# Routing tile by tile into own row regions per expert, with the shared experts' second product behind the routed loop

## The chip, the cores and the metric

One core of one Trainium2 chip runs the kernel. The metric is device time in microseconds (us). The core has five engines that each run their own list of instructions in order and meet only at semaphores: TensorE (PE, matrix products; PEld is its weight load), VectorE (DVE), ScalarE (ACT), GpSimd (POOL) and SyncE (SP, which here only issues DMAs). ACT and POOL issue DMAs too. PE writes its products into eight PSUM banks; everything else that an engine reads or writes lies in SBUF; DRAM is reached by DMA alone.

## The reference

For 8 sequences of 128 tokens (T = 8 token tiles of 128 rows, D = 256), the reference computes a cross attention and then a mixture of experts, both as residuals:

```
h   = x + softmax(mask(LN(x) @ mem.T / sqrt(D))) @ mem        # mask per sequence
hn  = LN(h)
aff = sigmoid(hn @ wa);  top 2 of 16 experts, shares normalised to sum 1
expert_e(v) = (gelu(v @ g_e + gb_e) * (v @ w1_e + b1_e)) @ w2_e + b2_e     # D=256 -> F=128 -> D=256
out = h + hn + sum of 2 shared experts(hn) + sum over the 2 chosen of share * expert(hn)
```

LN has no learned scale. All of it is float32.

## The kernel before

**Attention (tiles 0 to 7).** SP loads x and mem in three groups, then the small weights. DVE makes mean and variance of a tile and centres it, POOL raises the variance to -0.5 two tiles at a time (`inverse_deviation`, L333), PE turns tile and memory (L405, L409), ACT copies them out of PSUM (L690), PE makes scores (L419) and adds the mask (L422), DVE takes the maximum (L833), ACT the exponential (L694), PE turns and reads out (L438, L472), DVE adds to x (L890) and makes the second moments (L805). The eight tiles go through every step one behind the other.

**Routing.** POOL makes 1/sqrt(variance) (L339), ACT and DVE normalise alternate tiles (L720, L908), PE turns them (L491), multiplies by `wa` (L503), and DVE finds the two largest logits (L920, L924). Only when all eight tiles are there does DVE compute, for all tiles at once, how many tokens each expert has, where its tiles of 128 slots begin and which slot each token gets (L939 to L993, ranks by PE at L520), and the expert of each of NT = 31 slot tiles (L1011). 31 tiles are enough whatever the routing is; unused slots hold a token number past the end, so their result rows are dropped. Then POOL scatters the rows into `slots_dram` by 16 indirect DMAs (L375, one for each token tile and choice), which SP has cleared before (L283, 31 x 128 rows of 258 words). SP waits for all 16 and then reads slot tiles (L296), twelve ahead.

**Shared experts.** Meanwhile PE makes gate and up of the two shared experts (L530, L579, L540), turns the combine table (L511), makes their second product (L562), adds the biases of all experts weighted by the shares (L570), and DVE adds it to the residual (L1027). `stay_warm` products (L444) fill PE in some waits.

**Routed loop (31 slot tiles).** PE, in order for step s: turn slot tile s (L640), gate and up of tile s-1 (L653, L661), second product of tile s-2 (L671). ACT copies the turned tile (L763), applies Gelu (L770) and multiplies the result by the share that travelled with the slot row (L778). DVE copies the expert's gate and up weights, whose number is only known on the chip, into a ring of three (L1036), and multiplies gate and up (L1045). POOL scatters the 128 result rows into `results_dram` (L382), through a ring of eight.

**End.** When all results are written, SP and ACT read them back (L256, four DMAs of 256 KB each), DVE adds both choices to the residual (L1068, 16 additions), SP writes out.

The listing has the line numbers of the profile.

## Time and profile before

| | us |
|---|---|
| median of 3 runs (lowest, highest) | 130.44 (130.27, 131.21) |
| the profiled execution, its own time | 129.63 |
| its span, first to last instruction | 127.9 |
| busy in the span: PE / PEld / DVE / ACT / POOL | 104.8 / 87.2 / 60.3 / 56.3 / 63.5 |
| mean granted TensorE clock, share of full speed | 0.924 |

Busy time is summed over the span and hides that the stages differ. A row of the timeline gives the start and length of an instruction, or of several merged (x2, x4); successive instructions of one engine overlap a little, so the distance of two starts is what an instruction costs in a row of many. In brackets stands how long the engine was idle before and what released it.

### The profile page before, as it was taken

How to read it: one execution, taken by the hardware profiler on the slowest of the kernel's cores; microseconds unless marked ns; L12 is line 12 of the kernel's file. 1: busy time of each engine (PE TensorE's matmuls, PEld its weight loads, DVE VectorE, ACT ScalarE, POOL GpSimd, SP SyncE). 2: the span in 40 equal slices, each digit the busy share in tenths (PEclk: the TensorE clock that was granted, in tenths of full speed). 3: DMA queues.
4: the chain of work that ended last, by engine and by line, in shares of the span. 5: the costliest groups of instructions: out<-in, count | busy, mean ns of one | idle time of the engine just before them, and what ended most of it. 6: DMA issues, size and time to landing. Idle time of an engine off the chain costs nothing.

```text
span 127.9 us, 2339 instructions
## 1 busy us (share of the span) xinstructions
PE 104.8 (82%) x666; PEld 87.2 (68%) x666; DVE 60.3 (47%) x218; ACT 56.3 (44%) x154; POOL 63.5 (50%) x93
## 2 busy tenths in 40 slices
PE   6999989989899999990999999999999999600000
PEld 6987766888344488780899999999999999400000
DVE  0696588967892013272054444444444444100772
ACT  4148853787602130000356666666666666500000
POOL 3447502589138787860006666666666666740000
PEclk9999999999999999995599999999999999995555
DMA  3899999999999992324942544545553200006975
GB/s 119 272 325 277 345 317 333 221 311 319 320 319 348 326 347 100 124 83 131 276 131 68 158 114 141 160 149 169 155 164 102 82 0 3 0 0 207 344 266 170
DMA packets 28506, 24.93 MB, mean 195 GB/s; under 512 B 2833, under 2 KB 27469, under 8 KB 28494
## 3 DMA queue, kind: packets, MB, share of 16 engines
q1 hardware_dynamic: 25150, 19.52, 52.7%
q0 software_dynamic: 2256, 4.22, 9.9%
q10 hardware_dynamic: 1088, 1.05, 2.5%
q8 instruction: 5, 0.08, 0.3%
q14 instruction: 7, 0.06, 0.2%
HBM read 15.42 MB, written 11.32 MB: 209 GB/s over the span
## 4 chain that ended last, share of the span: by engine, by line
PE 35%; issue 22%; POOL 22%; DMA 8%; DVE 6%; ACT 3%; ACTq 1%; POOLq 1%; DVEq 0%
POOL results_dram L382 19%; DMA xm_t<-results_dram 6%; PE bank L562 5%; PE bank L540 5%; PE bank L444 4%; PE bank L530 3%; PE bank L570 3%; PE bank L419 3%; POOL rstd L339 2%; PE bank L405 2%; DMA results_dram<-r_out,slots_in 2%; DVE stats L805 2%; PE bank L409 1%; PE bank L653 1%; PE bank L640 1%
## 5 line engine op out<-in xcount | busy, mean ns | idle before, releaser
L382 POOL DMA_INDIRECT results_dram<-r_out,slots_in x31 | 30.6, 986 | 26.1 <-issue 16.3
L1045 DVE SCALAR_TENSOR_TENSOR r_yt<-bank,w_now,r_gated 128x128 f32<-128x128 f32 x31 | 10.9, 351 | 29.2 <-PE bank L661 29.2
L778 ACT ACTIVATE r_out<-bank,slots_in 128x256 f32<-128x256 f32 x31 | 14.7, 474 | 15.7 <-PE bank L671 15.7
L375 POOL DMA_INDIRECT slots_dram<-rows,slot x16 | 15.6, 978 | 8.9 <-issue 4.6
L653 PE MATMUL bank<-slots_t,w_now 128*128 128x128 f32 x124 | 19.5, 281 | 0.0
L661 PE MATMUL bank<-slots_t,w_now 128*128 128x128 f32 x124 | 19.4, 280 | 0.0
L671 PE MATMUL bank<-w_d,r_yt 128*128 x62 | 18.6, 382 | 0.1
L763 ACT COPY slots_t<-bank 128x256 f32<-128x256 f32 x31 | 11.3, 365 | 15.5 <-PE bank L640 15.4
L653 PEld LDWEIGHTS bank<-slots_t,w_now 128*128 128x128 f32 x124 | 16.8, 196 | 0.4 <-ACT slots_t L763 0.4
L661 PEld LDWEIGHTS bank<-slots_t,w_now 128*128 128x128 f32 x124 | 16.8, 197 | 0.0
L640 PE MATMUL bank<-ident,slots_in 128*128 128x128 f32 x62 | 12.4, 287 | 2.9 <-issue 2.9
L1036 DVE COPY w_now<-w_gu 128x514 f32 x31 | 13.0, 421 | 2.4 <-issue 2.1
L640 PEld LDWEIGHTS bank<-ident,slots_in 128*128 128x128 f32 x62 | 8.9, 148 | 6.1 <-issue 3.1
L770 ACT ACTIVATE r_gated<-bank,w_now 128x128 f32<-128x128 f32 x31 | 11.4, 368 | 0.9 <-PE bank L653 0.8
L1068 DVE TENSOR_TENSOR acc<-xm_t,acc 128x256 f32<-128x256 f32 x16 | 5.7, 419 | 9.8 <-DMA xm_t<-results_dram 9.8
L671 PEld LDWEIGHTS bank<-w_d,r_yt 128*128 128x128 f32 x62 | 9.4, 192 | 0.5 <-issue 0.5
L337 POOL TENSOR_SCALAR var_eps<-mean_var 128x2 f32<-128x2 f32 x8 | 1.8, 220 | 13.2 <-DVE mean_var L811 13.1
L444 PE MATMUL bank<-zeros 128*128 128x128 f32 x40 | 7.4, 351 | 1.1 <-DVE zeros L825 1.1
L444 PEld LDWEIGHTS bank<-zeros 128*128 128x128 f32 x40 | 6.5, 251 | 1.5 <-DVE zeros L825 1.1
L1021 DVE SCALAR_TENSOR_TENSOR y_t<-bank,bias_t,gated 128x512 f32<-128x512 f32 x4 | 2.9, 740 | 9.5 <-PE bank L562 9.5
L540 PE MATMUL bank<-hn_t,wu 128*128 128x512 f32 x16 | 7.2, 592 | 0.0
L562 PE MATMUL bank<-wd,y_t 128*128 128x256 f32 x32 | 7.1, 379 | 0.0
(106 smaller groups left out, 159.8 us busy)
## 6 DMA issues: line engine op xcount, KB each, us to landing
slots_dram<-empty SPq DMA_DIRECT2D x1, 3999.0 KB, 17.1
slots_in<-slots_dram SPq DMA_DIRECT2D x31, 129.0 KB, 2.1
w_gu<-in_L_ffn_rg_dram SPq DMA_DIRECT2D x8, 256.0 KB, 5.4
w_gu<-in_L_ffn_rw_dram SPq DMA_DIRECT2D x8, 256.0 KB, 5.5
w_d<-in_L_ffn_rw_dram SPq DMA_DIRECT2D x4, 512.0 KB, 5.6
xm_t<-results_dram ACTq DMA_DIRECT2D x4, 256.0 KB, 5.8
xm_t<-results_dram SPq DMA_DIRECT2D x4, 256.0 KB, 5.4
out_dram<-acc SPq DMA_DIRECT2D x8, 128.0 KB, 2.3
```

The lines of the kernel that those rows point to most:

```text
L375: pool.indirect_dma_start(out=slots_dram[:, :], out_offset=bass.IndirectOffsetOnAxis(ap=slot[:, k, t:t + 1], axis=0), in_=rows[:, k, t, :] ...
L382: pool.indirect_dma_start(out=results_dram[:, :], out_offset=bass.IndirectOffsetOnAxis(ap=slots_in[:, c % SLOT_RING, :].bitcast(U32)[:, D: ...
L444: pe.matmul(bank[b][:, 0:P], zeros[:, :], zeros[:, :], start=True, stop=True)
L540: mm = pe.matmul(bank[UP_BANK[e][h]][:, :], wu[:, e, c, :], hn_t[:, c, h * HALF:(h + 1) * HALF], start=(c == 0), stop=(c == KC - 1))
L562: mm = pe.matmul(down_place(t), y_t[:, q, r * P:(r + 1) * P], wd[:, e, :], start=(e == 0 and t % 2 == 0), stop=False, skip_group_check=True)
L640: mm = pe.transpose(bank[c % 2][:, k * P:(k + 1) * P], slots_in[:, c % SLOT_RING, k * P:(k + 1) * P], ident[:, :])
L653: mm = pe.matmul(bank[2 + c % 2][:, 0:P], w_now[:, c % WEIGHT_RING, k * F:(k + 1) * F], slots_t[:, c % 2, k, :], start=(k == 0), stop=(k = ...
L661: mm = pe.matmul(bank[4 + c % 2][:, 0:P], w_now[:, c % WEIGHT_RING, (KC + k) * F:(KC + k + 1) * F], slots_t[:, c % 2, k, :], start=(k == 0 ...
L671: pe.matmul(bank[6 + c % 2][:, 0:D], r_yt[:, c % 2, :], w_d[:, bass.ds(expert[c], 1), :], start=True, stop=True).then_inc(r_down_made, 1)
L770: act.activation(r_gated[:, c % 2, :], bank[2 + c % 2][:, 0:P], ACT.Gelu, bias=w_now[:, c % WEIGHT_RING, GU:GU + 1]).then_inc(r_gelu_made, 1)
L778: act.mul(r_out[:, c % OUT_RING, :], bank[6 + c % 2][:, 0:D], slots_in[:, c % SLOT_RING, D + 1:D + 2]).then_inc(r_out_copied, 1)
L1036: dve.tensor_copy(w_now[:, c % WEIGHT_RING, :], w_gu[:, bass.ds(expert[c], 1), :].rearrange("p o m -> p (o m)")).then_inc(w_now_made, 1)
```

## The change

- **Own regions.** `slots_dram` gives each of 16 experts a region of N = 1024 rows. A token's slot is its expert's base plus the number of earlier tokens of that expert, so a token tile can be scattered as soon as it is routed. The base is laid into the PSUM bank of the counts by one product (`bases`), and `ranks(t)` and `count(t)` add up as the tiles come. The first 128 rows of each region are cleared (16 x 64 descriptors of two rows, from a tile of 64 partitions). A row carries 256 values, twice its token's number and its eight ranked experts (265 words). The share no longer travels with it.
- **Tile by tile.** Attention, second norm, logits, choice, slot and scatter of one tile run among those of the others, in an order written out by hand for PE, ACT, DVE and POOL. Logits come from h itself, not the normalised tile, with the mean of each column of `wa` taken off; the factor 1/sqrt(variance) is applied to the two best values later. POOL's second deviations come in three groups, (0,1), (2,3,4) and (5,6,7), standing in its list between the scatters.
- **31 slot tiles again**: 16 first tiles, one for each expert, whose weights are used in place, and 15 extra tiles, whose expert and first row are found by `tables`, spread over the first seven steps of the loop on DVE; their weights (770 wide now, with the second product's) are copied. For each tile DVE finds the destinations (`find_dest`). Shares are made in steps 7 to 12.
- **Shared experts.** Gate and up stay ahead of the loop; turning the combine table, second product and biases now follow it on PE. ACT issues the loads of mem. SP loads routed weights by pairs, the last three pairs among the reads of slot tiles. hn is added to the residual by DVE in steps 8 to 15 (POOL did it before). Results are read back tile by tile, both choices of a token together, and the share is applied as they are added.

```diff
-    NT = K * T + E - 1
+    XT = K * T - 1
+    NT = E + XT
...
+            first_rows = slots_dram.rearrange("(e r) d -> e (r d)", e=E)[:, 0:P * ROW]
+            sp.dma_start(first_rows.rearrange("e (p m) -> p e m", p=P // 2),
+                         empty[:, :].rearrange("p (o m) -> p o m", o=1).broadcast_to([P // 2, E, 2 * ROW])
+                         ).then_inc(slots_cleared, 16)
...
+            load_pair(3)
+            sp.wait_ge(slots_sent[T - 4], 16 * K)
+            load_pair(4)
...
+            for t in range(T):
+                sp.wait_ge(slots_sent[t], 16 * K)
+            read_first(0, 6)
+            load_pair(5)
+            read_first(6, 10)
+            load_pair(6)
+            read_first(10, E)
+            load_pair(7)
+
+            sp.wait_ge(extras_made, 2)
+            first_row = loaded(SP, extra_row[0:1, :], (E - 1) * N + N - P)
...
+            def send_rows(t):
+                pool.wait_ge(slot_made, t + 1)
+                pool.wait_ge(hn_made, t + 1)
+                for k in range(K):
+                    pool.indirect_dma_start(
+                        out=slots_dram[:, :], out_offset=bass.IndirectOffsetOnAxis(ap=slot[:, t, k:k + 1], axis=0),
+                        in_=rows[:, t, :], in_offset=None).then_inc(slots_sent[t], 16)
...
+            second_deviations(0)
+            pool.wait_ge(rows_token_made, 1)
+            pool.wait_ge(slots_cleared, 16)
+            send_rows(0)
+            send_rows(1)
+            second_deviations(1)
+            send_rows(2)
+            send_rows(3)
+            send_rows(4)
+            second_deviations(2)
+            send_rows(5)
+            send_rows(6)
+            send_rows(7)
...
+            read_out(7)
+            shared_gate(0, 0)
+            turn_h(6)
+            ranks(5)
+            shared_gate(0, 1)
+            logits(6)
+            shared_up(0, 0)
+            turn_h(7)
+            ranks(6)
+            shared_up(0, 1)
+            logits(7)
+            turn_hn(2)
+            pe.wait_ge(h_made, T)
+            shared_gate(1, 0)
+            ranks(7)
+            count(T - 1).then_inc(ranks_made, 1)
+            turn_hn(3)
+            shared_gate(1, 1)
...
+            pe.wait_ge(combine_made, 1)
+            pe.wait_ge(slots_copied, NT)
+            pe.wait_ge(r_yt_made, NT)
+            pe.wait_ge(r_gelu_made, NT)
+            for t in range(T):
+                mm = pe.transpose(bank[COMBINE_BANK[t // 4]][0:EA, (t % 4) * P:(t % 4 + 1) * P], combine[:, t, :],
+                                  ident[:, :])
+            mm.then_inc(combine_turned, 1)
+            shared_down(0)
+            shared_down(1)
...
+            normalise(4)
+            copy_h(5)
+            copy_hn(0)
+            copy_probs(7)
+            copy_hn(1)
+            copy_h(6)
+            normalise(5)
+            normalise(6)
+            copy_h(7)
+            normalise(7)
+            copy_hn(2)
+            copy_hn(3)
...
+            def choose(t):
+                dve.wait_ge(logits_made, t + 1)
+                dve.max(best[:, t, :], bank[HN_BANK][:, LOGIT:LOGIT + E]).then_inc(best_made, 1)
...
+            def place(t):
+                dve.wait_ge(ranks_made, t + 1)
+                dve.tensor_tensor(slot_part[:, t, :, :], chosen[:, t, :, :],
...
+            add_readout(7)
+            second_moments(7)
+            choose(5)
+            second_shift(2)
+            place(5)
+            choose(6)
+            place(6)
+            choose(7)
...
             for c in range(NT):
+                find_dest(c)
                 multiply(c)
-                if c + 2 < NT:
-                    copy_weights(c + 2)
+                if c < 7:
+                    tables(c)
+                elif c <= 12:
+                    gates(c)
+                if c == 12:
+                    dve.wait_ge(extras_made, 2)
+                    expert = loaded(DVE, extra_expert[0:1, :], E - 1)
+                if 0 <= c + 2 - E < XT:
+                    copy_weights(c + 2 - E)
+                if 8 <= c < 16:
+                    add_hn(c - 8)
...
+            add_shared(0)
+            add_shared(1)
+            add_shared(2)
+            add_shared(3)
+            add_picked(0)
+            add_shared(4)
+            add_shared(5)
+            add_picked(1)
+            add_picked(2)
+            add_shared(6)
+            add_shared(7)
+            for t in range(3, T):
+                add_picked(t)
```

## Rows read from the trace of the kernel before

**Rows 1.** The page's chain that ended last: shares of the span by engine.

```profile
PE 35%; issue 22%; POOL 22%; DMA 8%; DVE 6%; ACT 3%; ACTq 1%; POOLq 1%; DVEq 0%
```

**Rows 2.** Busy time by window, 66 to 108 us: length, engines PE, PEld, DVE, ACT, POOL, clock, DMA.

```profile
66.00:108.00 42.00, 42.00 (x328) 39.29 (x328) 18.66 (x54) 28.14 (x84) 26.59 (x27) 1.00 0.38 111
```

**Rows 3.** Timeline of PE in the routed loop: start us, length us, instruction.

```profile
85.47 0.38 PE L640 MATMUL bank<-ident,slots_in 128*128 128x128 f32 x2
...
87.02 0.38 PE L640 MATMUL bank<-ident,slots_in 128*128 128x128 f32 x2
...
109.55 1.40 PE L671 MATMUL bank<-w_d,r_yt 128*128 x4
```

**Rows 4.** Timeline of POOL: a deviation, scatters into slots, last sends of results.

```profile
25.09 0.69 POOL L339 TENSOR_TENSOR rstd<-var_eps,power 128x2 f32<-128x2 f32 x1
...
36.78 1.22 POOL L375 DMA_INDIRECT slots_dram<-rows,slot  x1 [4.34 <-DVE slot L993]
38.31 0.96 POOL L375 DMA_INDIRECT slots_dram<-rows,slot  x1 [0.30 <-issue]
...
56.04 0.96 POOL L375 DMA_INDIRECT slots_dram<-rows,slot  x1 [0.30 <-issue]
...
110.11 0.98 POOL L382 DMA_INDIRECT results_dram<-r_out,slots_in  x1 [0.56 <-issue]
111.43 0.98 POOL L382 DMA_INDIRECT results_dram<-r_out,slots_in  x1 [0.34 <-issue]
112.72 0.99 POOL L382 DMA_INDIRECT results_dram<-r_out,slots_in  x1 [0.30 <-issue]
```

**Rows 5.** Timeline of SP's DMA issues: the first reads of slot tiles.

```profile
58.59 3.67 SPq L296 DMA_DIRECT2D slots_in<-slots_dram  x8
```

**Rows 6.** The page's DMA issues: queue, count, KB each, us from issue to landing.

```profile
slots_dram<-empty SPq DMA_DIRECT2D x1, 3999.0 KB, 17.1
slots_in<-slots_dram SPq DMA_DIRECT2D x31, 129.0 KB, 2.1
```

**Rows 7.** Timeline of PE ahead of the loop: shared up, combine turned, second product, biases, loop.

```profile
41.22 3.60 PE L540 MATMUL bank<-hn_t,wu 128*128 128x512 f32 x8
44.65 1.04 PE L511 MATMUL bank<-ident,combine 128*18 128x128 f32 x8
45.53 7.07 PE L562 MATMUL bank<-wd,y_t 128*128 128x256 f32 x32
52.53 3.71 PE L570 MATMUL bank<-b_rows,combine_t 18*128 18x256 f32 x16
...
60.68 1.13 PE L640 MATMUL bank<-ident,slots_in 128*128 128x128 f32 x4 [2.88 <-issue]
```

**Rows 8.** Timeline of DVE in the attention: moments, centring, readout added, two largest.

```profile
3.62 0.75 DVE L805 BATCH_NORM_STATS2 stats<-xs 128x6 f32<-128x256 f32 x2 [2.58 <-DMA xs<-in_x_dram]
...
4.51 0.60 DVE L817 TENSOR_SCALAR rows<-xs,mean_var 128x256 f32<-128x256 f32 x2
...
21.63 0.48 DVE L890 SCALAR_TENSOR_TENSOR acc<-bank,prob_scale,xs 128x256 f32<-128x256 f32 x1
...
30.84 0.18 DVE L920 MAX8 best<-bank 128x8 f32<-128x16 f32 x1 [0.78 <-PE bank L503]
```

**Rows 9.** Timeline of ACT: a tile normalised.

```profile
21.74 0.60 ACT L720 ACTIVATE rows<-acc,shift,rstd 128x256 f32<-128x256 f32 x1 [0.39 <-DVE shift L905]
```

**Rows 10.** Busy time by window around the loop's start; the clock stands behind POOL's column.

```profile
57.80:60.68 2.88, 0.00 (x2) 0.03 (x1) 0.77 (x2) 0.00 (x0) 0.00 (x0) 0.50 0.40 109
62.80:64.90 2.10, 2.10 (x16) 2.10 (x15) 0.69 (x2) 0.94 (x3) 0.00 (x0) 0.72 0.96 280
```

**Rows 11.** The page's costliest groups: busy us, mean ns of one, idle before, releaser.

```profile
L1036 DVE COPY w_now<-w_gu 128x514 f32 x31 | 13.0, 421 | 2.4 <-issue 2.1
```

**Rows 12.** Timeline behind the loop: read-back and the additions that end it.

```profile
115.01 2.64 ACTq L256 DMA_DIRECT2D xm_t<-results_dram  x4
...
123.51 2.10 DVE L1068 TENSOR_TENSOR acc<-xm_t,acc 128x256 f32<-128x256 f32 x6 [0.29 <-DMA xm_t<-results_dram]
```

More of the change, by code:

```diff
@@ L255, in read_back, with loaded @@
-        def read_back(engine, k, t):
-            engine.dma_start(picked[:, k, t:t + 2, :],
-                             results_dram[(k * T + t) * P:(k * T + t + 2) * P, :].rearrange("(t p) d -> p t d", p=P)
-                             ).then_inc(picked_in[t // 2][k], 16)
+        block = stack.enter_context(nc.Block())
+        def loaded(engine, values, most):
+            _, regs = nc.values_load_multi_w_load_instructions(
+                values, engines=(engine,), min_val=0, max_val=most,
+                skip_runtime_bounds_check_because="made on the chip as a minimum, or within the rows of its expert")
+            return regs
@@ new lines, in ranks, with shared_gate @@
+            def ranks(t):
+                if t:
+                    count(t - 1)
+                pe.wait_ge(chosen_made, t + 1)
+                for k in range(K):
+                    mm = pe.matmul(bank[RANK_BANK][:, t * E:(t + 1) * E], before[:, :], chosen[:, t, k, :],
+                                   start=False, stop=True, skip_group_check=True)
+                mm.then_inc(ranks_made, 1)
+            def shared_gate(i, c):
+                e, h = SHARED[i]
+                if c == 0:
+                    pe.wait_ge(hn_copied, 2 * h + 2)
+                    pe.wait_ge(w_in[e], 48)
+                mm = pe.matmul(bank[GATE_BANK[i]][:, :], wg[:, e, c, :], hn_t[:, c, h * HALF:(h + 1) * HALF],
@@ L602, in _, with shared_up @@
-            logits(T - 1)
-            for i in range(T - 4, KC * T // 2):
-                gate_part(i)
-            shared_gate(0, 1, 0)
-            ranks()
-            shared_gate(0, 1, 1)
-            pe.wait_ge(bias_copied, 2)
+            def shared_up(i, c):
+                e, h = SHARED[i]
+                mm = pe.matmul(bank[UP_BANK[i]][:, :], wu[:, e, c, :], hn_t[:, c, h * HALF:(h + 1) * HALF],
+                               start=(c == 0), stop=(c == KC - 1))
+                if c == KC - 1:
+                    mm.then_inc(up_made, 1)
@@ new lines, in stay_warm @@
+            def stay_warm(products):
+                for i in range(products):
+                    pe.matmul(bank[7][:, 0:P], zeros[:, :], zeros[:, :], start=True, stop=True)
+            pe.wait_ge(zeros_made, 1)
+            stay_warm(8)
+            pe.wait_ge(ident_made, 2)
+            turn_inputs(0)
+            stay_warm(1)
+            pe.wait_ge(ones_row_made, 1)
+            pe.wait_ge(sentinel_made, 1)
+            pe.wait_ge(shut_made, 1)
+            score(0)
+            turn_inputs(1)
@@ new lines, in _ @@
+            turn_h(1)
+            score(4)
+            turn_probs(3)
+            bases()
+            logits(1)
+            read_out(3)
+            pe.wait_ge(before_made, 1)
+            ranks(0)
+            turn_h(2)
+            turn_biases()
+            turn_inputs(5)
+            turn_probs(4)
+            ranks(1)
+            logits(2)
+            read_out(4)
+            turn_inputs(6)
+            score(5)
+            pe.wait_ge(bias_copied, 2)
+            turn_hn(0)
+            turn_h(3)
@@ new lines, in _ @@
+            turn_inputs(7)
+            logits(3)
+            score(6)
+            ranks(2)
+            turn_h(4)
+            turn_probs(5)
+            score(7)
+            logits(4)
+            read_out(5)
+            ranks(3)
+            turn_probs(6)
+            turn_hn(1)
+            turn_h(5)
+            read_out(6)
+            ranks(4)
+            turn_probs(7)
+            logits(5)
+            read_out(7)
+            shared_gate(0, 0)
+            turn_h(6)
+            ranks(5)
@@ L787, in _ @@
                     copy_out(s - LAST_LAG)
+            act.wait_ge(combine_turned, 1)
+            for q in range(2):
+                act.copy(combine_t[:, q * HALF:(q + 1) * HALF],
+                         bank[COMBINE_BANK[q]][0:EA, :]).then_inc(combine_copied, 1)
             for j in range(OUT_RING):
@@ L790, in _ @@
             for t in range(0, T, 2):
[L791 removed]
+                read_back(act, t + 1)
         @block.vector
         def _(dve):
[L795 to L806 removed]
@@ L992, in _ @@
-            with nc.allow_low_precision(reason="whole numbers below 2 ** 24"):
-                dve.tensor_reduce(slot[:, :, :], slot_part[:, :, :, :], AX.X, ALU.add).then_inc(slot_made, 1)
-            passed = routed(dve.tensor_tensor(past[:, :, :],
-                                              end[0:1, :].rearrange("p (o e) -> p o e", o=1)
-                                              .broadcast_to([1, TILE_NOS, E]),
-                                              tile_no[:, :, :], ALU.is_le))
```

1297 lines of the change are left out of this document (701 added, 596 removed).

## The prediction

> **What bounds the kernel now.** I read the chain that ended last first, then the busy table of the long middle stretch, then the engines' timelines. The chain gives POOL and "issue" 44% of the span and PE 35% [rows 1], as if the 31 sends of results were the limit of the routed loop. The busy table says otherwise: from 66 to 108 us PE is busy 42.00 of 42.00 us at full clock, POOL 26.59 [rows 2]. One slot tile costs PE 1.55 us, the distance between two turns of a slot tile [rows 3]. POOL's sends stand 0.56 us idle each and show their own pace only at the end, where PE has stopped feeding them: 111.43 to 112.72, 1.29 us [rows 4]. So the loop is PE's, 31 x 1.55 = 48.0 us, and PE leaves it at 109.55 + 1.40 = 110.95 [rows 3].
>
> What decides when the loop starts is the scatter. POOL begins it at 36.78, when all eight tiles are routed, and begins the last of the 16 at 56.04 [rows 4]; SP reads slot tiles from 58.59 [rows 5], 2.1 us later they land [rows 6], and PE starts at 60.68 after 2.88 us of idling [rows 7]. PE had finished the shared gates and ups at 44.65 [rows 7]. Everything between, second product and biases included, is cover for the scatter. Span = 60.68 + 50.27 (loop) + 16.95 (from PE's last product to the end) = 127.9.
>
> **The change, part by part.** I rebuild the span in the same three pieces. P is the moment at which PE leaves the loop, F the start of the first scatter.
>
> *First scatter, F.* It needs the slot and norm of tile 0 and the cleared regions. DVE's list up to the first slot holds 10 moments (0.37 us from start to start, plus 0.17 for the wait on their own aggregate: 5.4), 6 centrings (0.27: 1.6), 3 readouts (0.45: 1.4) and some 25 small instructions (0.18 at most, less where they overlap: 3.3), the mask row 0.6: 12.3 us [rows 8]. The first tile of x is there at 3.6 [rows 8]. For the first two tiles' round trips through PE and ACT, when DVE has nothing else, I add 3.5 us, an estimate: F = 19.4. Below that lies 15.9 (no such waits), above it twice the waits, 23. The clear carries 2.17 MB instead of 4.0, which took 17.1 us in a busy queue [rows 6]: 9.3 us by bytes, issued at about 5 behind 2 MB of inputs, so done at about 17, just under F. The new clear is read from 64 partitions, which no row shows; against the bytes its price lies between 0 and the doubling of 9.3 us, which would set F at 26. I take 19.8, nearer to the row. The Trainium skill (SBUF — State Buffer, Door 1: The DMA port swizzle) says that partitions 0 to 63 reach half of the SBUF ports and gives 196 GB/s for them; by that figure the clear would take an estimated 11 us, F would be about 20 to 21 and the sum 1 us longer.
>
> *Loop start, F + 29.6.* POOL is the spine here, because its list puts the deviations of tiles 2 to 4 and 5 to 7 behind scatters that are already waiting. A scatter costs 1.53 us while DVE is busy (36.78 to 38.31) and 1.27 after (17.73 us for 14) [rows 4]. Four scatters 1.53 + 3 x 1.27 = 5.3; a deviation 1.05 (0.69 for the power and 0.35 for the small instruction before it and the hand-over) [rows 4]; shift and norm of tile 2, 0.2 + 0.6 [rows 9], before POOL can go on; six scatters 7.6; the last deviation 1.05: F + 15.8. Queued behind that wait are DVE, which stands at `second_shift(2)` and with it the choices of tiles 6 and 7, and PE, which stands at `ranks(6)`. Then in series: eleven small DVE instructions 1.0, ranks 0.15, half an up product 0.86 (a shared gate or up is 3.43 / 2 = 1.72 [rows 7]), logits 0.3, a pair turned 0.44, half a gate 0.86, ranks and counts 0.3, the last pair turned 0.44: F + 20.15. Behind it PE still has 11 halves of shared gate and up, 9.45 us: F + 29.6 = 49.4. The slots are ready earlier: six more scatters from F + 15.8, the last begun at F + 22.1, read 2.55 us later as before (56.04 to 58.59 [rows 4, 5]) and landed 2.1 us on, F + 26.8 [rows 6]. So the scatter, which is late now, is covered by 2.8 us of gate and up; PE is late next. ACT's list and the routed weights lie beside this and cost nothing: on SP, pair 4 waits for the fifth token tile's scatter and pairs 5 to 7 for all of them, and the loop comes to pair 5 with the eleventh slot tile, 15 us after its start; without that cover the loop would stand for a load. The mem loads moved to ACT's queue end before ACT has its first copy to make.
>
> *Loop.* PE's products per slot tile are the same: 48.0, and 0.9 to fill and drain: P = 49.4 + 48.9 = 98.3. Before it took 50.27, because the clock was at 1.2 GHz when it began (0.50, then 0.72 [rows 10]). DVE gains work: it is busy 18.66 of 42 us now, 0.69 a tile [rows 2]. In the extra steps it has multiply 0.35, two destinations 0.4 and a copy of 770 instead of 514 columns, by width 0.42 x 1.5 = 0.63 [rows 11]: 1.4 us, under 1.55 by 0.15. The tables put up to five more instructions into a step; a product waits for DVE only a step later, so I cost them at nothing. If that cover goes, see the third rival. hn's eight additions, POOL's until now, add 0.35 each to steps 8 to 15, where DVE has little else. `loaded` on DVE (15 values) is a single stop at step 12.
>
> *End, P + 19.0.* PE now does behind the loop what it did ahead of it: 0.88 + 7.00 + 3.65 = 11.5 us [rows 7]. Results land and are read back beside it: 115.01 - 110.95 = 4.1, and data for the last additions 8.5 later [rows 12], P + 12.6, no later than the last shared pair. Then DVE adds the last shared pair 0.85, and tiles 3 to 7, each two dependent additions, 0.84 (0.35 each in a row [rows 12], and a wait): 4.2; the last tile's write 2.3 (123.51 + 2.10 to 127.9). P + 11.5 + 0.1 + 0.85 + 4.2 + 2.3 = P + 19.0, against 16.95 now: 2.05 us given back.
>
> *Sum.* 49.4 + 48.9 + 19.0 = 117.3 us of span. The profiled execution has 1.73 us around its span (129.63 - 127.9), and its time is 0.81 below the median of the runs: 117.3 + 1.73 + 0.81 = 119.8, said as 120.
>
> **The rivals.**
> *1. Scatters stall beside DVE (slower).* Today 14 of the 16 scatters run while DVE is almost idle; in the new order they all run in its busiest stretch. For: the one that met a working DVE took 1.22 instead of 0.96 us [rows 4]. Against: in the loop DVE copies 514 fp32 columns for every send [rows 11], and a send still takes 0.98 [rows 4]. At 1.53 for all, the ten ahead of the last deviation cost 2.4 us: 122. It becomes slower than now when a scatter takes 2.4 us, since ten then cost 11 us; at 2.6 the sum is 133. The Trainium skill (SBUF — State Buffer, the "DVE blocks DMA" trap) states that descriptors of a GpSimd DMA cannot be written while DVE runs a two-port fp32 copy, and has one going from 620 to 3100 ns; by that rule this rival would hold. The loop's sends do not bear it out here. 122 with chance 0.12, 133 with 0.06.
> *2. The clock falls while PE waits at `ranks(6)`.* It was at 1.2 GHz after the wait at 57.80 and at 0.72 between 62.80 and 64.90 [rows 10]. The new wait is about as long; the fall would cost 1.5 to 3 us of gate and up: 122.5. Against: gates lie before and behind it. 0.18.
> *3. DVE becomes the loop's bound* in the 7 table steps and 15 extra steps, say by 0.15 us each: 22 x 0.15 = 3.3: 123. 0.10.
> *4. The hand-written order loses more than I see*, each engine in turn standing at a hand-over; F at 23 to 25: 124 to 125. 0.10.
> *5. It does better:* F at 17, a shorter last addition: 116.5. 0.08.
> The rest, 0.32, is the forecast itself, 118 to 121.5; with it the clock, the stall at 122 and the other rivals short of 125 fill most of the weight. The change not doing its work (loop start unmoved at 60) would give 60 + 48.9 + 19.0 = 127.9 of span, no change: 0.04.
>
> **The numbers.** 120 us, range 116 to 125.5: the forecast, rivals 1 (at 122), 2, 3, 5 and most of 4. About 1% is what a measurement of this kernel tells from no change (130.27 to 131.21). Faster 0.90, same 0.04, slower 0.06, the last from rival 1 at 133.
>
> **What would show it.** Right: PE's first slot turn at 47 to 52 us, its loop still 1.55 us a tile, POOL's scatters 1.27 to 1.53 us apart in 10 of 16 cases, PE idle around 33 to 36 us at `ranks(6)`, eleven us of products behind the loop, the last additions on DVE without a wait for DMA. Wrong: a first scatter after 24 us, scatters 2 us apart, a loop start after 55, a step above 1.65 us, or DVE waiting for read-back at the end.

## The result

| kernel | median of its runs, us (lowest, highest) | over the kernel before, 95% interval |
|---|---|---|
| before | 130.36 (129.98, 131.21) | |
| after | 125.76 (124.93, 126.55) | 0.9638 [0.9542, 0.9734] |

Faster by 3.6%, and 5.8 us above the 120 that was forecast, just outside the range. The profiled execution took 126.55 with a span of 124.8. Its four runs fall into two pairs: spans of 123.1 and 123.2 at a mean granted clock of 0.97, and of 124.6 and 124.8 at 0.96; the profile is that of the longest. Where the clock was low in the other three is not on record. This kernel and those below that have the same instructions up to the first scatter begin it between 24.02 and 25.58 us, so this stretch alone varies by 1.6 us. Now and then an execution of a kernel is some per cent slower as a whole; the ratios of this document leave such executions out, the medians and ranges do not.

In the three pieces of the prediction, P being the moment at which PE leaves the loop:

| piece of the span | before | forecast | after | after - forecast |
|---|---|---|---|---|
| first scatter, F | 36.8 | 19.8 | 24.02 | +4.2 |
| F to loop start | 23.9 | 29.6 | 31.34 | +1.75 |
| loop start to P | 50.3 | 48.9 | 49.35 | +0.45 |
| P to the end | 16.95 | 19.0 | 20.1 | +1.1 |
| span | 127.9 | 117.3 | 124.8 | +7.5 |

Against before, the loop start came 5.3 us earlier (60.68 to 55.36), the loop gave 0.9 us and the end cost 3.1: 3.1 us of span.

### The profile page after: what moved, and what is told of

The parts are those of the page before. It is cut to its first block, busy times and chain, and to the rows that moved or that the text cites. A ratio compares the mean times of both kernels' runs of the same rounds, so it can differ in the third digit from the quotient of the medians.

```text
span 124.8 us, 2448 instructions
## 1 busy us (share of the span) xinstructions
PE 109.7 (88%) x686; PEld 88.8 (71%) x686; DVE 75.2 (60%) x279; ACT 57.2 (46%) x156; POOL 56.9 (46%) x83
## 3 DMA queue, kind: packets, MB, share of 16 engines
HBM read 15.53 MB, written 9.45 MB: 200 GB/s over the span
## 4 chain that ended last, share of the span: by engine, by line
PE 68%; POOL 8%; issue 6%; DMA 6%; DVE 6%; ACT 2%; SPq 2%; DVEq 0%; POOLq 0%
PE bank L723 11%; PE bank L743 11%; PE bank L733 11%; POOL slots_dram L431 6%; PE bank L760 6%; DMA xs<-in_x_dram 6%; PE bank L706 5%; PE bank L589 5%; PE bank L582 4%; PE bank L764 3%; DVE acc L1273 2%; PE bank L508 2%; POOL rstd L425 1%; ACT rows L816 1%; PE bank L497 1%
## 5 line engine op out<-in xcount | busy, mean ns | idle before, releaser
L469 POOL DMA_INDIRECT results_dram<-r_out,dest x31 | 30.6, 986 | 27.0 <-DVE dest L1227 15.7
L904 ACT COPY r_out<-bank 128x256 f32<-128x256 f32 x31 | 11.6, 373 | 16.2 <-PE bank L743 16.2
L1218 DVE COPY w_now<-weights 128x770 f32 x15 | 12.1, 808 | 0.8 <-PE bank L743 0.2
L706 PE MATMUL bank<-ident,slots_flat 128*128 128x128 f32 x62 | 11.6, 272 | 0.0
L723 PE MATMUL bank<-slots_t,weights 128*128 128x128 f32 x64 | 9.9, 277 | 0.2 <-ACT slots_t L888 0.2
L743 PE MATMUL bank<-weights,r_yt 128*128 128x256 f32 x32 | 9.7, 384 | 0.2 <-issue 0.2
L733 PE MATMUL bank<-slots_t,weights 128*128 128x128 f32 x64 | 9.8, 275 | 0.0
L733 PE MATMUL bank<-slots_t,w_now 128*128 128x128 f32 x60 | 9.2, 275 | 0.0
L723 PE MATMUL bank<-slots_t,w_now 128*128 128x128 f32 x60 | 9.1, 275 | 0.0
L743 PE MATMUL bank<-w_now,r_yt 128*128 128x256 f32 x30 | 9.1, 384 | 0.0
L723 PEld LDWEIGHTS bank<-slots_t,weights 128*128 128x128 f32 x64 | 8.4, 191 | 0.5 <-ACT slots_t L888 0.5
L733 PEld LDWEIGHTS bank<-slots_t,weights 128*128 128x128 f32 x64 | 8.4, 192 | 0.0
L723 PEld LDWEIGHTS bank<-slots_t,w_now 128*128 128x128 f32 x60 | 7.9, 191 | 0.1
L733 PEld LDWEIGHTS bank<-slots_t,w_now 128*128 128x128 f32 x60 | 7.9, 192 | 0.0
## 6 DMA issues: line engine op xcount, KB each, us to landing
slots_flat<-slots_dram SPq DMA_DIRECT2D x31, 132.5 KB, 3.2
```

What stands on the lines that cost most here:

```text
L469: pool.indirect_dma_start(out=results_dram[:, :], out_offset=bass.IndirectOffsetOnAxis(ap=dest[:, c:c + 1], axis=0), in_=r_out[:, c % OUT_ ...
L706: mm = pe.transpose(bank[SLOT_BANK[c % 2]][:, k * P:(k + 1) * P], slots_in[:, c % SLOT_RING, k * P:(k + 1) * P], ident[:, :])
L723: mm = pe.matmul(bank[R_GATE_BANK[c % 2]][:, 0:P], weights_of(c)[:, k * F:(k + 1) * F], slots_t[:, c % 2, k, :], start=(k == 0), stop=(k = ...
L733: mm = pe.matmul(bank[R_UP_BANK[c % 2]][:, 0:P], weights_of(c)[:, (KC + k) * F:(KC + k + 1) * F], slots_t[:, c % 2, k, :], start=(k == 0), ...
L743: pe.matmul(bank[R_DOWN_BANK[c % 2]][:, 0:D], r_yt[:, c % 2, :], weights_of(c)[:, GU + 2:WIDTH], start=True, stop=True).then_inc(r_down_ma ...
L904: act.copy(r_out[:, c % OUT_RING, :], bank[R_DOWN_BANK[c % 2]][:, 0:D]).then_inc(r_out_copied, 1)
```

## The profile after

The page's chain that ended last, shares by engine, and its row of PE's granted clock in 40 slices of the span (3.1 us each).

```profile
PEclk9999599999779999999999999999999999999995
...
PE 68%; POOL 8%; issue 6%; DMA 6%; DVE 6%; ACT 2%; SPq 2%; DVEq 0%; POOLq 0%
```

The chain is PE's now, where [rows 1] had POOL and "issue" at 44%. The clock falls in slice 5 (12.5 to 15.6 us) and, less, in 11 and 12; the last slice lies behind PE's work.

Busy time by window: length, then PE, PEld, DVE, ACT, POOL, clock, DMA share, GB/s.

```profile
11.00:12.00 1.00, 0.00 (x0) 0.00 (x0) 0.96 (x6) 0.55 (x2) 0.92 (x3) 1.00 1.05 396
...
14.00:15.00 1.00, 1.00 (x7) 1.00 (x6) 0.97 (x4) 0.19 (x1) 0.00 (x0) 0.50 0.98 197
16.00:23.05 7.05, 6.96 (x46) 5.34 (x45) 5.20 (x26) 4.02 (x14) 1.77 (x6) 1.00 0.99 271
24.00:44.00 20.00, 16.86 (x107) 12.63 (x107) 11.00 (x59) 9.96 (x28) 13.60 (x16) 0.91 0.65 190
34.00:36.00 2.00, 2.00 (x12) 1.68 (x11) 1.18 (x5) 1.48 (x4) 1.39 (x3) 0.51 0.35 118
55.36:104.71 49.35, 48.88 (x375) 44.97 (x374) 36.55 (x130) 31.29 (x92) 28.46 (x29) 1.00 0.54 163
```

PE stands idle at 11 to 12 us, and what follows runs at the lower level, 1.2 GHz, as in [rows 10]: 0.50 at 14 to 15. The same happens at 34 to 36, after PE had stood idle for 1.35 us up to 31.43. From 16 us to the release of the first scatter PE is busy 6.96 of 7.05 us, DVE 5.20. In the loop PE is busy 48.88 of 49.35 us and DVE 36.55, 74% instead of the 44% of [rows 2] and still under PE.

Timeline of PE: start us, length us, instruction, and in brackets the idle time before it and what ended it.

```profile
12.06 0.80 PE L597 MATMUL bank<-zeros 128*128 128x128 f32 x2 [1.55 <-DVE wa_c L983]
...
14.14 0.64 PE L491 MATMUL bank<-ident,xc 128*128 128x128 f32 x2
...
31.43 0.70 PE L508 MATMUL bank<-mem,probs_t 128*128 128x256 f32 x2 [1.35 <-ACT probs_t L807]
...
41.84 0.41 PE L517 MATMUL bank<-ident,acc 128*128 128x128 f32 x2 [0.88 <-DVE rows L992]
...
45.92 1.02 PE L582 MATMUL bank<-hn_t,wg 128*128 128x512 f32 x2
...
55.36 0.60 PE L706 MATMUL bank<-ident,slots_flat 128*128 128x128 f32 x4
...
103.40 1.31 PE L743 MATMUL bank<-w_now,r_yt 128*128 128x256 f32 x4
...
111.28 1.99 PE L760 MATMUL bank<-wd,y_t 128*128 128x256 f32 x8
...
114.26 1.99 PE L760 MATMUL bank<-wd,y_t 128*128 128x256 f32 x8
```

At 12.06 PE has waited 1.55 us for DVE's `wa_c`. A pair of turns takes 0.43 us behind it (14.14) and 0.22 at full clock. From 45.92 to 55.36 the 11 halves of shared gate and up take 9.44 us, the last work of PE before the loop; PE enters the loop without a wait, where [rows 7] had one of 2.88 us. P is 103.40 + 1.31 = 104.71; behind it a shared pair costs 114.26 - 111.28 = 2.98 us.

Timeline of POOL, with the deviations (rstd) and the scatters into slots, against [rows 4].

```profile
24.02 1.23 POOL L431 DMA_INDIRECT slots_dram<-rows,slot  x1 [2.94 <-ACT rows L816]
...
29.43 0.89 POOL L425 TENSOR_TENSOR rstd<-var_eps,power 128x3 f32<-128x3 f32 x1
32.03 1.09 POOL L431 DMA_INDIRECT slots_dram<-rows,slot  x1 [1.71 <-ACT rows L816]
...
38.49 0.96 POOL L431 DMA_INDIRECT slots_dram<-rows,slot  x1 [0.30 <-issue]
...
39.84 0.89 POOL L425 TENSOR_TENSOR rstd<-var_eps,power 128x3 f32<-128x3 f32 x1
...
48.90 0.96 POOL L431 DMA_INDIRECT slots_dram<-rows,slot  x1 [0.30 <-issue]
```

From 32.03 to 38.49 six scatters come 1.27 us apart, but for the first, 1.39, while DVE is busy 11.00 of 20 us (24 to 44). The longer distance belongs to the first scatter of a row and not to a busy DVE: the one at 24.02 takes 1.53 us, the next ones, beside the same busy DVE, 1.27 again.

Timeline of DVE: the landing of x tiles 4 and 5, a stop in the loop, the end, against [rows 8, 12].

```profile
10.09 0.43 DVE L929 BATCH_NORM_STATS2 stats<-xs 128x6 f32<-128x256 f32 x1 [0.98 <-DMA xs<-in_x_dram]
...
77.97 0.43 DVE L1243 TENSOR_TENSOR acc<-acc,rows 128x256 f32<-128x256 f32 x1 [1.88 <-issue]
...
117.35 0.76 DVE L1263 TENSOR_TENSOR acc<-bank,acc 128x256 f32<-128x256 f32 x2 [0.39 <-PE bank L764]
118.02 4.66 DVE L1273 SCALAR_TENSOR_TENSOR acc<-slots_flat,share,acc 128x256 f32<-128x256 f32 x10
```

Timelines of ACT (the norm of tile 0, against [rows 9]) and of SP (first reads of slots, against [rows 5]).

```profile
22.45 0.60 ACT L816 ACTIVATE rows<-acc,shift,rstd 128x256 f32<-128x256 f32 x1 [0.89 <-DVE shift L977]
```

```profile
51.48 2.72 SPq L359 DMA_DIRECT2D slots_flat<-slots_dram  x6
```

The page's groups of sends and weight copies (count, busy us, mean ns of one, idle before; against [rows 11]) and of DMA issues (count, KB each, us to landing; against [rows 6]).

```profile
L469 POOL DMA_INDIRECT results_dram<-r_out,dest x31 | 30.6, 986 | 27.0 <-DVE dest L1227 15.7
...
L1218 DVE COPY w_now<-weights 128x770 f32 x15 | 12.1, 808 | 0.8 <-PE bank L743 0.2
...
slots_flat<-slots_dram SPq DMA_DIRECT2D x31, 132.5 KB, 3.2
slots_dram<-empty SPq DMA_DIRECT2D x1, 2120.0 KB, 14.8
```

The clear was issued at 4.0 and had landed at 18.8. F was released by ACT (22.45 + 0.60), so the clear did not set it.

## The experiments

The state of the theory at the start: **A**, the first scatter is late because PE stood waiting for `wa_c` and then worked at half clock, and the loop start follows POOL's list of scatters and deviations, with PE's last halves behind it. **B**, the input's landing and the amount of DVE's work set F, and the loop start is PE's whatever POOL does. For each kernel the times are medians; the ratio is to the kernel before on the same chip.

**e1: keep PE busy where it waited.** Seven spans of filler products ahead of the wait for `wa_c`, six ahead of the second idle stretch at 30 us.

```diff
+            stay_warm(7, 6)      # PE, ahead of the read-out of tile 0; second argument: bank
...
+            stay_warm(6)         # PE, ahead of read_out(5)
```

> Seven filler products on PE ahead of its wait for the centred wa, six ahead of the read-out of tile 5; nothing else changes. Theory A (the granted clock): in the changed kernel PE stands 1.55 us from 10.5 to 12.06 and 1.4 us from 30.0 to 31.4, and the clock is then at 0.50 from 12 to 15.5 and from 33 to 36 us. The first fall lies on the path to the first scatter. With PE kept busy the clock stays at 1.00 there, the first scatter moves from 24.0 to 22.2 us, the loop starts at 53.6 instead of 55.4 and the time is 124.0 (1.5 to 1.9 less than the 125.8 of the changed kernel). Theory B (late input, and POOL's list): the first scatter is late because tiles 4 and 5 of x land at 10.1; then the clock may stay up, but the first scatter stays at 23.5 to 24 and the time at 125 to 126.

PE's filler and the first scatter in this kernel's timelines:

```profile
10.39 1.95 PE L597 MATMUL bank<-zeros 128*128 128x128 f32 x16
...
53.51 0.60 PE L708 MATMUL bank<-ident,slots_flat 128*128 128x128 f32 x4
```

```profile
22.20 1.23 POOL L431 DMA_INDIRECT slots_dram<-rows,slot  x1 [2.94 <-ACT rows L818]
```

F is 22.20 as theory A has it, the loop starts at 53.51 and the clock's row shows no fall ahead of the end. The time does not show it: 125.85 (124.58 to 128.43), ratio 0.9581 [0.95, 0.9662], against 0.9638 for the change; the execution with this profile took 124.58. The two longest executions had a mean clock of 0.964 and 0.956, so it was low somewhere in them, fillers or not. For the profile A holds, for the time it is inconclusive.

**e2: the deviations one tile's scatters earlier on POOL.**

```diff
             send_rows(0)
-            send_rows(1)
             second_deviations(1)
+            send_rows(1)
...
-            send_rows(4)
             second_deviations(2)
+            send_rows(4)
```

> POOL's list only: the deviations of tiles 2 to 4 stand ahead of the scatter of tile 1, those of tiles 5 to 7 ahead of the scatter of tile 4, instead of one and one token tile later. Theory A (POOL's list is the spine: deviations queue behind scatters that are ready): the last deviation ends at 37.2 instead of 40.7 us, PE's loop starts at 52 instead of 55.4, the time is 122.4. Theory B (PE's and ACT's own order is the limit, POOL only looks like it): the last deviation is earlier but the loop starts at 54.5 or later, time 125 or more.

```profile
24.08 1.23 POOL L431 DMA_INDIRECT slots_dram<-rows,slot  x1 [2.94 <-ACT rows L816]
...
36.23 0.89 POOL L425 TENSOR_TENSOR rstd<-var_eps,power 128x3 f32<-128x3 f32 x1
37.31 1.09 POOL L431 DMA_INDIRECT slots_dram<-rows,slot  x1 [0.20 <-issue]
```

F is the same 24.08; the last deviation ends at 37.12 instead of 40.73, and the loop starts at 51.76, both 3.6 us earlier. Time 123.45, ratio 0.9476 [0.9413, 0.954]. POOL's list was the spine between the first scatter and the loop. In both kernels, and in e1 and e6, the loop starts 14.6 us behind the end of the last deviation. Also to be seen: a scatter right behind a deviation starts 0.2 us after it (37.31), one behind a wait for ACT 0.8 to 0.97 us after ACT's end (31.23 to 32.03 and 23.05 to 24.02 in the changed kernel).

**e3: the last additions in pairs of tiles.** Both first choices of two tiles, then both second ones, so that an addition does not wait for the one before it.

```diff
+        order = [(t + i, k) for t in range(0, T, 2) for k in range(K) for i in range(2)]
```

> The additions of the read-back alone: both choices of two tiles in turns, so that no addition waits for the one just before it. Theory A (DVE is the end's bound and dependent pairs cost 0.13 us a tile): the last ten additions take 4.0 instead of 4.66 us and the time is 125.1, 0.6 to 0.8 less than the changed kernel. Theory B (the end is bound by the read-back's data or by PE's shared second product): no change, 125.8.

```profile
119.36 3.25 DVE L1278 SCALAR_TENSOR_TENSOR acc<-slots_flat,share,acc 128x256 f32<-128x256 f32 x8
```

An addition now takes 0.41 us (3.25 for 8) instead of a mean of 0.47 (4.66 for 10), and the tail is 124.8 - 106.04 = 18.8 us instead of 20.1. The edit does two things: it changes the pace, and it leaves 8 additions behind the last shared pair where there were 10. At 0.40 from start to start, ten additions would take 4.0 us, as theory A expected; the two fewer account for the other 0.8. The time, 126.08, ratio 0.9666 [0.9607, 0.9725], is no better: in the profiled run the clock fell in slices 5 and 6, for longer, and the loop started at 56.88. The edit does not touch that stretch; what the tail gave, this execution's start took.

**e4: all scatters behind the last deviation**, as far as possible the order of before, with everything else as changed.

```diff
-            send_rows(0)
-            send_rows(1)
             second_deviations(1)
...
+            for t in range(T):
+                send_rows(t)
```

> All 16 scatters held back behind the last deviations on POOL; everything else as in the changed kernel, so this undoes the scattering tile by tile. Theory A (scattering early is what moved the loop's start): the first scatter starts at about 36 us, the last at 55, slots are there at 60 to 61, the loop starts at 60.5 to 62 instead of 55.4, the time is 131 to 133. Theory B (the gain comes from the shared second product leaving the stretch ahead of the loop): the loop starts at 57 or earlier, time 127 or less.

```profile
60.62 1.31 PE L700 MATMUL bank<-ident,slots_flat 128*128 128x128 f32 x4 [8.80 <-DMA slots_flat<-slots_dram]
```

PE waits 8.80 us for the slots and starts the loop at 60.62, where before did (60.68). Time 133.53, ratio 1.0106 [1.001, 1.0202]; the execution with this profile took 134.53. So nothing of the gain is left without the early scattering, and the rest of the change costs, about 1% by a ratio whose interval begins just above 1.

**e5: the shared second product left out** (its banks hold the biases alone).

```diff
-                for e in range(SH):
-                    pe.matmul(down_place(t), y_t[:, e, t * P:(t + 1) * P], wd[:, e, :], ...)
+                pass
```

> Left out: the shared experts' second product (32 products, 7.0 us of PE behind the loop); its banks hold only the biases. Theory A (behind the loop three things run beside each other: PE's products, the way of the results through DRAM and back, and 16 additions on DVE in a row at the end; PE's products only just outlast the read-back): the first read-back is there at P + 8.3 as in the changed kernel, the 16 additions follow at 0.47 us each, the write 2.1: the tail is 8.3 + 7.5 + 2.1 = 17.9 us instead of 20.1, the time about 123.5, 2.2 less than the changed kernel's 125.8. Rival B (the end is PE's alone): all 7.0 us go, the tail is 13, the time 118.8. Rival C (the additions' own pace alone sets the end, from a point that PE does not touch): the tail stays 20, no change.

```profile
113.52 1.00 DVE L1271 SCALAR_TENSOR_TENSOR acc<-slots_flat,share,acc 128x256 f32<-128x256 f32 x2 [2.68 <-DMA slots_flat<-results_dram]
```

The tail is 124.4 - 105.98 = 18.4 us, 1.7 less than after for 7 us of PE's work less; DVE now waits 2.68 us for the read-back. That is theory A, 0.5 us longer than expected. That rests on one profile: the time, 125.79 (123.0 to 126.33), says little, since the start was late here too (loop at 56.63).

**e6: x ahead of the router's weights and of part of mem on the queues.**

```diff
-            sp.dma_start(wa_sb ...)
             load_x(3)
             load_x(4)
+            sp.dma_start(wa_sb ...)
+            for g in (3, 4):                 # mem groups, on ACT before
+                sp.dma_start(mem ...)
```

> Only the order of the loads is changed: SP issues all of x before the router's weights, and two groups of the memory tokens behind them. Theory A (tiles 4 and 5 of x land at 10.1 because they share the DMA engines with loads that are needed later; this costs the first scatter 1 us or more): x tiles 4 and 5 land by 8.5, the first scatter starts at 22.5 to 23.2 instead of 24.0, the loop at 53.8 to 54.6 instead of 55.4, the time 124.8. PE's later wait for the router's weights may give a part back. Rival B (the loads are at the limit of the engines and the order is already right for what DVE does first; the fall of PE's clock at 12 us, not the landing, carries the delay): the first scatter stays within 0.4 us of 24.0 and the time within 0.5 us of 125.8.

```profile
11.78 0.49 PE L600 MATMUL bank<-zeros 128*128 128x128 f32 x2 [1.12 <-DVE wa_c L986]
...
53.46 0.60 PE L709 MATMUL bank<-ident,slots_flat 128*128 128x128 f32 x4
```

```profile
22.14 1.23 POOL L434 DMA_INDIRECT slots_dram<-rows,slot  x1 [2.94 <-ACT rows L819]
```

F is 22.14, earlier than theory A had it: PE's wait for `wa_c` shrank from 1.55 to 1.12 us and the clock stayed at 1.00 behind it. So in these profiles landing and clock are one chain: x late, `wa_c` late, PE idle, clock down. Time 124.78, ratio 0.962 [0.9512, 0.9729]: three of its four runs, 124.63 to 124.9, lie just under the two faster runs of the changed kernel (124.93 and 125.04), so the times do not show that the order of loads, and not the execution, kept the clock up.

**e8: e1, e2 and e3 together; e7: these and e6.**

> The three single edits together: fillers that keep PE busy where it waited at 10.5 us and at 30 us, the deviations on POOL one tile's scatters earlier each, the last additions in pairs of tiles that do not depend on each other. Theory A (they lie in series: first scatter, then POOL's list up to the last deviation, then the tail): first scatter 22.2, loop start 22.2 + 27.7 = 49.9, PE out of the loop at 99.2, tail 18.8: span 118.0 and 119.7 us of time. Rival B (an earlier last deviation only uncovers the next wait: the slots read at F + 26.8 + 0.9): loop start no earlier than 50.6, and the time 120.5 or more. Rival C (the gain of the fillers is lost in the time as it was for them alone, 125.85): 122 to 123.

> The three edits of e8 and the order of loads of e6 together. Theory A (the landing of x tiles 4 and 5 also lies in series): first scatter at 21.2, loop start at 49, time about 118.8, 0.9 less than the kernel with the three edits alone. Rival B (the landing was hidden behind the fall of the clock or the order of loads was right): the same as the kernel with the three edits within 0.4 us, or slower, where PE now waits for the router's weights.

e8's timelines of PE and DVE, between them its busy time in a window (columns as above):

```profile
51.03 0.60 PE L710 MATMUL bank<-ident,slots_flat 128*128 128x128 f32 x4
```

```profile
35.30:51.00 15.70, 15.42 (x63) 7.97 (x60) 4.94 (x20) 7.54 (x13) 8.28 (x9) 1.00 0.50 153
```

```profile
35.87 0.16 DVE L981 SCALAR_TENSOR_TENSOR shift<-mean_var,rstd 128x3 f32<-128x3 f32 x1 [0.86 <-POOL rstd L427]
...
109.61 1.67 DVE L1280 SCALAR_TENSOR_TENSOR acc<-slots_flat,share,acc 128x256 f32<-128x256 f32 x4 [1.72 <-DMA slots_flat<-results_dram]
```

e8: F 22.46, loop start 51.03 (49.9 was expected), P 100.46, tail 19.1; 121.37, ratio 0.9342 [0.9272, 0.9412]. e7: F 22.52, 51.10, 120.99, ratio 0.9333 [0.9276, 0.939]. Two things add up to less than expected. With the clock held, x first brings nothing (rival B of e7): F is 22.52 with it and 22.46 without. And PE is busy 15.42 of the 15.70 us from 35.3 to 51.0: the deviation (DVE's shift behind it begins at 35.87) holds it no more, its own list does. The slots, read from 48.05 in 3.3 us, come at about the same time. In the tail DVE now waits 1.72 us for the read-back, as in e5.

**e9: a small POOL instruction between wait and scatter**, in e8's kernel.

```diff
                 pool.wait_ge(hn_made, t + 1)
+                pool.memset(touch[:, t:t + 1], 0.0)
                 for k in range(K):
```

> The kernel with the three edits, with one small POOL instruction (a memset of 128 x 1) between the waits of a token tile and its two scatters. It asks where the 0.9 us between the end of the normalised rows on ACT (21.56) and the start of the first scatter (22.46) belong. Theory A (they belong to the scatter itself: it is prepared only once the wait before it has passed): the memset stands about 0.1 us behind the end of ACT's instruction, the scatter still about 0.9 us behind the wait, 0.8 behind the memset's end. Rival B (a wait on POOL is what costs 0.9, whatever stands behind it): the memset starts 0.9 us after ACT's end and the scatter 0.2 to 0.3 us behind it. In either case the pace in a row, 1.27 us, shows whether the memset costs anything there.

```profile
21.71 0.10 POOL L433 MEMSET touch<- 128x1 f32 x1 [2.12 <-ACT rows L822]
22.56 1.23 POOL L435 DMA_INDIRECT slots_dram<-rows,slot  x1 [0.75 <-issue]
...
26.93 1.09 POOL L435 DMA_INDIRECT slots_dram<-rows,slot  x1 [0.17 <-issue]
```

The memset starts 0.14 us after ACT's end (20.97 + 0.60), the scatter 0.75 us behind the memset. So the lead is the scatter's, as theory A has it, and it is short (0.17 behind the memset, line of 26.93) where POOL had been working and not waiting. This kernel ran once, in 120.83 us, as fast as e8: the memsets cost nothing that one run can show.

**e10: tile 0's steps ahead of tile 1's**, in e8's kernel; **e11**: e10 with the load order of e6 and four spans of filler for seven.

```diff
+            second_shift(0)          # DVE
+            place(0)
             choose(1)
-            second_shift(0)
-            place(0)
...
+            bases()                  # PE
+            ranks(0)
             logits(1)
...
-            bases()
-            ranks(0)
```

> The kernel with the three edits, and in the two hand-written orders the steps of tile 0 ahead of those of tile 1: on DVE the shift of tiles 0 and 1 and the place of tile 0 ahead of the choice of tile 1, on PE the ranks of tile 0 ahead of the logits of tile 1. No instruction is added or taken away. Theory A (the first scatter is late by the order as well as by the work: POOL's deviation is there 0.9 us before DVE uses it): first scatter 21.6 instead of 22.46. What follows of it: theory A1 (POOL's list is the spine): the loop starts at 50.2 and the time is 120.5; rival A2 (PE's own list, which runs without a wait from 35 us on, is the spine now): the loop starts within 0.3 us of 51.0 and the time stays at 121.2. Rival B (order does not matter, since PE is busy all the time before the first scatter): first scatter within 0.2 us of 22.46.

> The order of e10, the loads of x first, and 8 filler products fewer... that is 4 spans of filler in place of 7 where PE waits for the router's weights, besides the other edits of the kernel with all four. Theory A (the four and the order lie in series): first scatter 21.0 to 21.2, time 119.8 to 120.5. Rival (PE's own list behind the first scatters is the limit): first scatter as early, loop start at 50.5 to 51, time 120.7 to 121.2.

```profile
21.82 1.23 POOL L433 DMA_INDIRECT slots_dram<-rows,slot  x1 [2.01 <-ACT rows L820]
...
25.84 0.23 POOL L425 TENSOR_SCALAR var_eps<-mean_var 128x3 f32<-128x3 f32 x1 [1.53 <-DVE mean_var L975]
```

e10: F is 21.82, 0.64 earlier than e8 by order alone, but POOL then waits 1.53 us for tile 4's moments, which come 0.4 later than in e8 (25.42); the loop starts at 51.45. 121.03, ratio 0.9315 [0.9274, 0.9355]. e11: F 21.41, loop 51.05, 120.88, ratio 0.9302 [0.9262, 0.9341]. The first scatter moved nearly as theory A says (21.6 and 21.0 to 21.2), and nothing of it reached the loop: PE's list is the limit now (rival A2, and e11's rival). e11 has the best median, 7% under before; e7, e8, e10 and e11 lie within 0.5 us and cannot be told apart.

## Why the prediction was off, by its steps

**First scatter: the step that failed.** F was forecast at 19.8 and came at 24.02, more than half of what the span was off; the forecast's own signs of being wrong, a first scatter after 24 us and a loop start after 55 (55.36), both came. F was built as 3.6 for the first tile, 12.3 of DVE's work, 3.5 of waits and 0.4 towards the clear. Up to the release at 23.05, DVE began at 3.4 and was busy 13.3, so work was 1.0 too low, and waits were 6.35, 2.85 too low; 0.97 stood between release and scatter and was not in the sum; the clear cost nothing. 3.4 + 13.3 + 6.35 + 0.97 = 24.02. The mistake was more than sizes: F was worked out on DVE's list with a lump for waits, and from 12 us on PE was the engine that was busy nearly throughout, with an order written by hand and some 3 us of it at half clock. Holding the clock gave 1.6 to 1.9 us back (e1, e6, e8), the order 0.64 (e10), and 0.9 is the scatter's lead behind a wait (e9). That the clock matters does not hang on one execution: in the four profiles with the start of the changed kernel (its own, e2, e3, e5) the clock falls between 11 and 12.1 us and F is 24.02 to 25.58; in the six with fillers (e1, e7 to e11) it stays up and F is 21.41 to 22.56. The 21.41 of e11, with all of this mended but the lead, is still 1.6 above the forecast; what makes up the part beside the lead no run shows. The lead could have been read in the trace of before: its first scatter, too, begins 0.9 us behind the end of DVE's last slot; [rows 4] show 4.34 us of idle time before it, and I read only the scatters that followed in a row.

**F to the loop start.** The spine was right: POOL's four scatters and a deviation ended at F + 6.3 (6.35 was forecast), the scatters kept 1.27 us, the 11 halves took 9.44 us (9.45). One price in it was right for a wrong reason: 1.53 us is what the first scatter of a row costs, not one beside a busy DVE. Of the +1.75, 0.91 had come by the end of the last deviation (F + 16.71 against F + 15.8), 0.80 of it the lead a second time, behind the norm of tile 2 (31.23 to 32.03); 0.84 are hand-overs between PE and DVE from there to 45.92. e2 shows the spine by moving it. That slots would not be late was right but close: the last scatter begins at 48.90, SP reads at 51.48, 2.58 later as in [rows 5], and the reads take 3.2 us instead of the 2.1 of [rows 6], with six reads of 132.5 KB issued in a row; 54.7 against PE's 55.36, a cover of 0.7 us where 2.8 was forecast.

**Loop.** 1.55 us a tile held, DVE under PE. The copies of 770 columns take a mean of 0.81 us, not the 0.63 by width, and were covered; the mean is a mixture of 0.55 and 0.86, see the rivals. The +0.45 follows a stop of DVE, 1.88 us ahead of 77.97, with no releaser in the profile; it stands in step 12, where the code loads 15 values into DVE's registers (`loaded`). I had named this stop and priced it at nothing. That it is the same one is argued from its place; no run took it away.

**End.** PE's products took 12.6 us and not 11.5: done in four pairs, each pair of second product and biases costs 0.3 us more than its share of one list of 32 and one of 16 did. The ten last additions took 4.66 and not 4.2: the second of a tile starts 0.51 us behind the first, for which it waits (118.02 to 118.53), and the next tile's first 0.40 us behind that (118.93). The rest was 0.4 shorter. That the last additions would not wait for the read-back held; the first two, at 112.99, had waited 0.85 us for it, and e5 and e8 show how near the others were.

**The rivals.** Scatters beside a busy DVE kept 0.96 us and a pace of 1.27, and sends beside the copies of 770 fp32 columns a mean of 0.99, so rival 1 cost no time. By the Trainium skill (SBUF — State Buffer, the "DVE blocks DMA" trap) a DMA issued on POOL stalls where DVE runs a two-port fp32 copy. None of these copies of weights stood beside the scatters. In the loop they met the sends, and there the traces agree that one holds up the other, by 0.2 to 0.3 us; whether these copies ran in the two-port form no row says. e1's profile has the cases side by side, sends first, then copies:

```profile
78.69 0.98 POOL L469 DMA_INDIRECT results_dram<-r_out,dest  x1 [0.68 <-DVE dest L1229]
...
89.51 1.19 POOL L469 DMA_INDIRECT results_dram<-r_out,dest  x1 [0.36 <-DVE dest L1239]
91.06 0.98 POOL L469 DMA_INDIRECT results_dram<-r_out,dest  x1 [0.35 <-DVE dest L1239]
```

```profile
78.94 0.55 DVE L1220 COPY w_now<-weights 128x770 f32 x1
...
90.02 0.56 DVE L1220 COPY w_now<-weights 128x770 f32 x1 [0.18 <-PE bank L745]
91.57 0.86 DVE L1220 COPY w_now<-weights 128x770 f32 x1 [0.18 <-PE bank L745]
```

Where the copy begins 0.25 us behind its send (78.69, 78.94), neither is longer. Where it begins 0.51 us behind it, one of the two is: the send takes 1.19 us and ends 0.12 us behind the copy (89.51, 90.02), or the copy takes 0.86 (91.06, 91.57). All 149 copies that begin so, in the twelve profiles that have them, show the one or the other; in the changed kernel's own profile it is the copy each time, which is why its sends look untouched. In the kernel before, the copies of 514 columns that meet a send begin, but for the last, 0.13 to 0.14 us behind it, and both look untouched. Since PE bounds the loop, the time does not show it.

Rival 2 named the right mechanism at the wrong place: the wait ahead of `ranks(6)` (0.88 us at 41.84) left the clock at full speed, the one for `wa_c` and the one at 30 us did not. The one at 30 us cost the loop's start nothing: F to the loop start is 31.34 us here and 31.30 in e3, where the clock stayed up behind the same wait. DVE did not become the loop's bound (rival 3). Nearest to what came was rival 4, the hand-written order, with F at 23 to 25 and 124 to 125 us, at a chance of 0.10; a list of hand-overs in the trace, each priced, would have given it more.

## What to carry to other kernels

Price a chain by the engine that is busy throughout, not by the one that is easiest to count, and put every hand-over into the sum, read from a row where the engine waited and not from rows in a row. Here, work that was pulled forward into the landing of the input met PE idle and then at half clock, so that the same late load cost twice. When one of several near-equal chains is shortened, look at how far behind the next one ends: in e8 POOL's list, the slots and PE's own list lay within 1 us of each other, and a first scatter 0.64 us earlier (e10) gave the loop's start nothing. Before a gain of 1 us is looked for in the time, look at how much the untouched stretches vary: F varied by 1.6 us among profiles with the same start, which is more than e3 saved.

## What the runs showed of the hardware

An indirect DMA on POOL starts 0.75 us behind an instruction that had just waited (e9) and 0.8 to 0.97 behind the engine it waits for, 0.2 us behind POOL's own work, 0.3 behind another one. It takes 0.96 us in a row, and 1.09 to 1.25 where it is the first behind a wait or a deviation, in every profile.

An indirect DMA on POOL and a copy of 770 fp32 columns on DVE get in each other's way: where the copy begins 0.51 us behind the DMA, it takes 0.86 us instead of 0.55, or the DMA takes 1.19 instead of 0.98 (149 cases).

PE's granted clock read 0.50 (1.2 GHz) for some 3 us from 12.1 on, after PE had stood idle for 1.55 us; for some 3 and 7 us after 1.79 and 2.15 us at the same place in e2 and e3; and stayed at 1.00 after 1.12 us there in e6. The length of the wait alone does not decide it. The 1.34 to 1.35 us of idle time at 30 us were followed by a fall in the changed kernel and in e6, and by none in e3 and e5; 2.26 us of idle time ahead of `ranks(6)` in e1 and e3 were followed by none.

A 128 x 256 addition on DVE starts 0.51 us behind the one whose result it waits for, and 0.40 us behind one that it does not need.
